# A recommendation tower on one core: a ninth table looked up by matmul in two blocks, and four moves in the order of the work around it

## What was changed

Table 20 becomes a ninth looked-up table, but only in blocks 2 and 3; in the other blocks it is gathered as before. In those two blocks its four gathers and four transposes go, and 16 matmuls and one one-hot per block come. It is loaded after the first layer's weights, rounded and split during the first gram of block 0. The first layer's weights are rounded in three chunks between the first three groups of block 0's second gram. In each block the dense part of the layer's second half no longer waits for the low halves of z (`zT_lo`) of the second tile. In the last block a part of the tile layers is moved ahead of the wait for z, and the last quarter of the first tile's first layer ahead of the last gram. To make room, w3 and b2 are loaded later into the place of the raw weights, and h2 lies in `gramsT`.

```diff
+    NINTH, NINTH_BLOCKS = 20, [2, 3]
+    ONEHOT = [f for group in LOOKUPS for f in group] + [NINTH]
...
+    def filled_of(g, s):
+        return [f for f in GROUPS[g] if not (f == NINTH and s in NINTH_BLOCKS)]
...
+    def hots_of(s):
+        return NO + (s in NINTH_BLOCKS)
...
# SyncE
             for c, at, row, n in W1Z_RUNS:
                 sp.dma_start(w1z_raw[c][at:at + n, :], w1[row:row + n, :]).then_inc(w1z_loaded, 16)
+            sp.wait_ge(lo_ready, ROWS_PLACES + 1)
+            load_table(NO)
             spread_ids(1, 1)
...
# TensorE, lookups between gram groups
-                parts = [(k, n) for k in range(t * NO // 2, (t + 1) * NO // 2) for n in range(4)]
+                parts = [(k, n) for k in range(t * HALF, HALF if t == 0 else hots_of(s + 1)) for n in range(4)]
+                share = -(-len(parts) // GP)
...
-                    for k, n in parts[2 * (g - 1):2 * g if g < GP - 1 else len(parts)]:
+                    for k, n in parts[share * (g - 1):share * g if g < GP - 1 else len(parts)]:
...
# TensorE, start of a block
+                    pe.wait_ge(zT_lo_ready, s * 2 - 1)
+                    layer1_dense(before, 1)
                     pe.wait_ge(zT_lo_ready, s * 2)
-                    layer1_dense(before, 1)
...
# TensorE, last block
-                    tile_dense(phase, 0)
                     rows_fill(s, 1, 3)
+                    tile_dense(phase, 0, 0)
+                    tile_dense(phase, 0, 1)
+                    wait_drained(pe, s, ROWT[1][DENSE_GROUP])
+                    tile_dense(phase, 1, 1)
                     z_fill(s, 0)
                     next_layer1(s - 1)
-                    wait_drained(pe, s, ROWT[1][DENSE_GROUP])
-                    tile_dense(phase, 1)
+                    tile_dense(phase, 1, 0)
                     first_tile_layer1(0)
                     first_tile_layer1(1)
                     rows_fill(s, 1, 4)
                     rows_fill(s, 1, 5)
                     first_tile_layer1(2)
+                    first_tile_layer1(3)
                     features_ready(s, 1)
                     gram(s, phase, 1, range(GP))
-                    first_tile_layer1(3)
                     tile_layer2(0, 0)
...
# ScalarE
                 for g in groups:
                     drain_gram(s, t, g)
+                    if s == 0 and t == 1 and g < ZC:
+                        high_w1z(g)
...
-                else:
-                    high_w1z()
-                drain_grams(s, 0, range(GP))
+                drain_grams(s, 0, range(0, 4))
+                if not mlp:
+                    high_table(NO)
+                drain_grams(s, 0, range(4, GP))
+                if not mlp:
+                    act.wait_ge(lo_ready, NT)
...
# VectorE
                 build(s + 1, 1)
+                build(s + 1, 2)
                 if not mlp:
-                    low_w1z()
-                build(s + 1, 2)
+                    split(NO)
...
                 build(s + 1, 6)
-                build(s + 1, 7)
+                if not mlp:
+                    for c in range(ZC):
+                        low_w1z(c)
+                for k in range(7, hots_of(s + 1)):
+                    build(s + 1, k)
```

More of the change, by code:

```diff
@@ L67, in dlrm_tower @@
     PARTS = [[0, 1, 2], [3], [4], [5]]
+    def filled_of(g, s):
+        return [f for f in GROUPS[g] if not (f == NINTH and s in NINTH_BLOCKS)]
     def gathers_of(s, t, part):
-        return [f for g in PARTS[part] for f in GROUPS[g] if f != NF and not by_row(s, t, f)]
+        return [f for g in PARTS[part] for f in filled_of(g, s) if f != NF and not by_row(s, t, f)]
     def gathers_until(s, t, part):
@@ L75, in dlrm_tower @@
     DENSE_SLOT = SLOTS.index(NF)
-    NG, NO = len(GATHERED), len(ONEHOT)
-    NT = NO + 1
+    NG, NT = len(GATHERED), len(ONEHOT)
+    NO, NI = NT - 1, NT + 1
     ROWS = tables[ONEHOT[0]].shape[0]
@@ L83, in dlrm_tower, with hot, groups_of, pair @@
     NL = len(LOOKUPS)
-    AT = [sum(len(x) for x in LOOKUPS[:g]) for g in range(NL)]
+    LOOKUPS = LOOKUPS + [[NINTH]]
+    AT = [sum(len(x) for x in LOOKUPS[:g]) for g in range(NL + 1)]
     HOTS = 2
     HALF = NO // 2
+    def hots_of(s):
+        return NO + (s in NINTH_BLOCKS)
+    def hot(s, k):
+        return sum(hots_of(u) for u in range(s)) + k
+    def groups_of(s):
+        return NL + (s in NINTH_BLOCKS)
+    def pair(s, g):
+        return sum(groups_of(u) for u in range(s)) + g
     assert AT[NL // 2] == HALF
@@ L116, in dlrm_tower @@
     assert QG * 4 * GC <= 512
-    assert sorted(ONEHOT + SLOTS) == list(range(F)) and all(tables[f].shape[0] == ROWS for f in ONEHOT)
+    assert sorted(ONEHOT[:NO] + SLOTS) == list(range(F)) and all(tables[f].shape[0] == ROWS for f in ONEHOT)
     ROWT = [[("rows", t, g) for g in range(len(GROUPS))] for t in range(2)]
@@ L148, in dlrm_tower @@
         ident16 = sb("ident16", [P, P], fp16)
-        table_hi = sb("table_hi", [RP, NO, CH, D], f32r)
-        table_lo = sb("table_lo", [RP, NO, CH, D], f32r)
-        ids_all = sb("ids_all", [P, NL, 2, SB], fp16)
+        table_hi = sb("table_hi", [RP, NT, CH, D], f32r)
+        table_lo = sb("table_lo", [RP, NT, CH, D], f32r)
+        ids_all = sb("ids_all", [P, NT, SB], fp16)
         onehot = sb("onehot", [RP, HOTS, CH, SB], f32r)
@@ L166, in dlrm_tower @@
         h1 = sb("h1", [P, N1 // P, SB], fp32)
-        h2 = sb("h2", [P, 2, N2], fp32)
+        h2 = gram_sb[:, 1].rearrange("p f q -> p (f q)")[:, 0:2 * N2].rearrange("p (t n) -> p t n", t=2)
+        head = sb("head", [P, 2, N2], fp32)
+        w3_rows, b2_rows = head[:, 0], head[:, 1]
         w1z_raw = [h1[0:ZK, 0:2, :].rearrange("p a b -> p (a b)"), h1[0:ZK, 2:4, :].rearrange("p a b -> p (a b)"),
-                   h2[0:ZK, :, :].rearrange("p a b -> p (a b)")]
+                   head[0:ZK, :, :].rearrange("p a b -> p (a b)")]
         y = sb("y", [P, TILES], fp32)
@@ L180, in dlrm_tower @@
                         place(gram_sb[:, :, :, :].rearrange("p a f q -> p (a f q)"), 0)])
-        assert len(table_raw) == NO and DENSE_SLOT * D >= ROWS_PLACES * CH * D
+        table_raw.append(table_raw[ROWS_PLACES])
+        assert len(table_raw) == NT and DENSE_SLOT * D >= ROWS_PLACES * CH * D
         w1z_hi = sb("w1z_hi", [ZK, ZC, N1], f32r)
@@ L210, in dlrm_tower @@
         gather_ids_loaded = sem("gather_ids_loaded")
-        table_loaded = [sem(f"table_loaded{k}") for k in range(NO)]
+        table_loaded = [sem(f"table_loaded{k}") for k in range(NT)]
         w1z_loaded = sem("w1z_loaded")
@@ L214, in dlrm_tower @@
         weights_loaded = sem("weights_loaded")
+        head_loaded = sem("head_loaded")
         rows_gathered = [[sem(f"rows_gathered{i}_{part}") for part in range(len(PARTS))] for i in range(2)]
@@ L270, in ids_half_of @@
         def ids_half_of(half):
-            return ids_all[0:RP, half * NL // 2:(half + 1) * NL // 2].rearrange("p g j c -> p (g j) c")
+            return ids_all[0:RP, half * HALF:(half + 1) * HALF + half]
         def spreads_until(s):
@@ L307, in load_dense, with load_table @@
                 sp.dma_start(rows[:, t, DENSE_SLOT, :], dense_v[:, tile, :]).then_inc(dense_loaded[t], 16)
-            for k, f in enumerate(ONEHOT):
-                rows_v = tables[f].rearrange("(p k) d -> p k d", k=CH)
+            def load_table(k):
+                rows_v = tables[ONEHOT[k]].rearrange("(p k) d -> p k d", k=CH)
+                sp.dma_start(table_raw[k][0:RS], rows_v[0:RS]).then_inc(table_loaded[k], 16)
+                sp.dma_start(table_raw[k][RS:RP], rows_v[RS:RP]).then_inc(table_loaded[k], 16)
+            for k in range(NO):
                 if k == ROWS_PLACES:
@@ L320, in _ @@
             sp.wait_ge(ids_ready, 1)
-            sp.dma_start(ids_dram, ids_rows[0:SUPER * NT, :]).then_inc(ids_stored, 16)
+            sp.dma_start(ids_dram, ids_rows[0:SUPER * NI, :]).then_inc(ids_stored, 16)
             sp.wait_ge(ids_stored, 16)
             def spread_ids(u, half):
-                sp.wait_ge(onehot_built, (u - 1) * NO + (half + 1) * HALF)
-                row = ids_dram[u * NT + half * HALF:u * NT + (half + 1) * HALF, :]
+                sp.wait_ge(onehot_built, hot(u - 1, HALF) if half == 0 else hot(u, 0))
+                row = ids_dram[u * NI + half * HALF:u * NI + (half + 1) * HALF + half, :]
                 if first_tile(u % RING) == 0:
-                    sp.dma_start(ids_half_of(half), bass.AP(row.tensor, row.offset, [[0, RP], [SB, HALF], [1, SB]])).then_inc(ids_spread[half], 16)
+                    sp.dma_start(ids_half_of(half), bass.AP(row.tensor, row.offset, [[0, RP], [SB, HALF + half], [1, SB]])).then_inc(ids_spread[half], 16)
                 else:
@@ L332, in spread_ids @@
                         sp.dma_start(ids_half_of(half)[:, :, (1 - t) * P:(2 - t) * P],
-                                     bass.AP(row.tensor, row.offset + t * P, [[0, RP], [SB, HALF], [1, P]])).then_inc(ids_spread[half], 16)
```

(100 more changed lines are left out.)

33 lines of the change are left out of this document (13 added, 20 removed).

## What the kernel has to compute

```python
e = jnp.stack([tbl_0[ids[:, 0]], ..., tbl_25[ids[:, 25]]], axis=1)      # 2048 x 26 x 128
combined = jnp.concatenate([e, r_dense_x[:, None, :]], axis=1)          # 2048 x 27 x 128
interact = jnp.einsum('bfd,bgd->bfg', combined, combined)
z = interact[:, _TRIU_I, _TRIU_J]                                       # the 351 pairs i < j
h = jnp.concatenate([z, r_dense_x], axis=1)                             # 2048 x 479
h = jnp.maximum(h @ W_top1 + b_top1, 0.0)                               # 512
h = jnp.maximum(h @ W_top2 + b_top2, 0.0)                               # 256
y = h @ W_top3
```

## Baseline

| | before |
|---|---|
| time, median of 3 runs | 392.74 us (391.58 to 394.54) |
| the profiled execution: its time, its span | 392.79 us, 390.7 us |
| PE (TensorE matmul) busy | 364.4 us, 93% |
| POOL (GpSimd) busy | 279.3 us, 71% |
| ACT (ScalarE) busy | 240.3 us, 62% |
| DVE (VectorE) busy | 211.3 us, 54% |

### One profiled run, no edit

The page is one execution under the profiler, slowest core; times in us unless marked ns, Lnnn a source line. Parts: engine busy times, 40 slices in busy tenths (PEclk is TensorE's granted clock), DMA queues, the critical chain, the costliest instruction groups (busy, mean ns, idle before and its releaser), DMA issues. The chain is left out here.

```text
span 390.7 us, 9335 instructions
## 1 busy us (share of the span) xinstructions
PE 364.4 (93%) x2910; PEld 348.0 (89%) x2910; DVE 211.3 (54%) x791; ACT 240.3 (62%) x713; POOL 279.3 (71%) x290
## 2 busy tenths in 40 slices
PE   2987698999999999999999999999999999999987
PEld 1876697989898998989998998989999898989885
DVE  7997347454474446463464447573664545740344
ACT  4653467656767566656667557665767557657562
POOL 5887777777777777777777777777777777777500
PEclk9999599999999999999999999999999999999999
DMA  8964623122132322223323232132323124122100
GB/s 207 251 154 113 181 56 89 50 70 76 51 89 57 83 57 66 72 57 62 78 58 89 50 90 57 50 89 56 83 56 90 50 56 95 50 55 55 48 2 1
DMA packets 23434, 30.24 MB, mean 77 GB/s; under 512 B 12722, under 2 KB 16378, under 8 KB 23385
## 3 DMA queue, kind: packets, MB, share of 16 engines
q0 software_dynamic: 9056, 18.56, 19.7%
q1 hardware_dynamic: 14329, 11.09, 10.6%
HBM read 29.59 MB, written 0.05 MB: 76 GB/s over the span
## 5 line engine op out<-in xcount | busy, mean ns | idle before, releaser
L399 POOL DMA_INDIRECT rows<-in_tbl,gather_ids x283 | 278.5, 984 | 88.5 <-issue 85.4
L709 ACT ACTIVATE gram_sb<-gramp 27x104 f32<-27x104 f32 x488 | 121.6, 249 | 73.0 <-PE gramp L505 66.3
L890 DVE TENSOR_SCALAR onehot<-ids_all 125x256 fp32r<-125x256 f16 x512 | 130.0, 315 | 63.9 <-PE lookp L449 59.5
L505 PE MATMUL gramp<-features 128*123 128x104 f32 x992 | 124.6, 271 | 7.0 <-ACT gram_sb L709 3.0
L505 PEld LDWEIGHTS gramp<-features 128*123 128x123 f32 x992 | 118.0, 190 | 9.3 <-issue 5.7
L449 PE MATMUL lookp<-onehot,table_hi 125*128 125x256 f32 x512 | 80.1, 298 | 3.9 <-DVE onehot L890 3.9
L449 PE MATMUL lookp<-onehot,table_lo 125*128 125x256 f32 x512 | 76.5, 293 | 0.0
L449 PEld LDWEIGHTS lookp<-onehot,table_hi 125*128 125x128 f32 x512 | 67.4, 195 | 6.4 <-DVE onehot L890 6.4
L449 PEld LDWEIGHTS lookp<-onehot,table_lo 125*128 125x128 f32 x512 | 66.9, 194 | 0.0
L901 DVE STREAM_TRANSPOSE gram_sb<-gram_sb 128x832 f32<-128x832 f32 (+2 forms) x18 | 17.1, 948 | 62.4 <-issue 43.9
L709 ACT ACTIVATE features<-fillp 128x512 f32<-128x512 f32 (+1 forms) x64 | 34.6, 546 | 7.4 <-PE fillp L476 7.0
(11 more groups left out here) (82 smaller groups left out, 237.7 us busy)
## 6 DMA issues: line engine op xcount, KB each, us to landing
rows_by_row<-in_tbl SPq DMA_DIRECT2D x640, 0.5 KB
rows<-in_tbl,gather_ids POOLq DMA_INDIRECT x283, 2.6
ids_all<-ids_dram SPq DMA_DIRECT2D x8, 250.0 KB
features<-in_tbl SPq DMA_DIRECT2D x4, 448.0 KB
ids_all<-ids_dram SPq DMA_DIRECT2D x12, 125.0 KB
rows<-in_r_dense_x SPq DMA_DIRECT2D x16, 64.0 KB
rows<-in_tbl SPq DMA_DIRECT2D x2, 448.0 KB
w_sb<-in_W_top SPq DMA_DIRECT2D x1, 512.0 KB
```

The lines of the kernel that those rows point to most:

```text
L399: pool.indirect_dma_start(rows[:, t, SLOTS.index(f), :], None, tables[f], bass.IndirectOffsetOnAxis(ap=gather_ids[:, s * 2 + t, f:f + 1], ...
L505: last = pe.matmul(bank[0:GW, q * 4 * GC:(q + 1) * 4 * GC], quad.rearrange("d j f -> d (j f)")[:, 0:GW], quad[:, :, 0:GC], start=True, sto ...
L709: return act.activation(o, i, ACT.Copy)
L890: last = dve.tensor_scalar(onehot[:, k % HOTS, c, :], ids_all[0:RP, g, j, :], float(c), None, ALU.is_equal)
```

## Measured

Change in run time: +0.98%.

The changed kernel takes 397.36 us (median of 4 runs, 394.02 to 398.64), the kernel before beside it 392.78 us (4 runs). The ratio is 1.0098 with a 95% interval of 1.007 to 1.0125: slower by about 1%, outside the range that was given. The profiled execution took 397.5 us with a span of 395.7 us, against a span of 390.7 us before.

A forecast was written before the change was run, and what follows sets the result against it. TensorE's own work was taken to bound the kernel, GpSimd's gathers close behind. Terms: 3.7 - 3.0 - 1.5 - 2.4 - 0.4 = -3.6 us, so 389.1 us, 8 times in 10 between 386.0 and 392.3.

The forecast's parts named there:

- The way in which I said it could end slower: Block 0's first gram: ninth table lands late behind the weights, ScalarE stalls it 3 us, half clock stays; 393.5 us or more.
- the reading that TensorE sets the pace: Whole span: TensorE, 93% busy, hardly waits for GpSimd's 283 gathers at 1.29 us each, which follow close behind.
- The terms other than the ninth table: Gains of 3.0 (weights stall), 1.5 (clock), 2.4 (low halves of z) and 0.4 us (last block).
- The 3.03 us stall of TensorE behind the rounding of the first layer's weights: Block 0: this TensorE wait goes entirely, 3.0 us gained.
- the clock: Around the weights stall: granted clock still falls to 0.50 but is back one or two us sooner, 1.5 us gained.
- The ninth table: Two blocks: 16 lookup matmuls each cost 4.1 us, less about 0.4 for four transposes; about 3.7 us lost.
- the four fewer gathers: GpSimd: 5.2 us less gathering lets TensorE gain up to about 5 us before gathers bind at the end.
- The hidden wait for the low halves of z at the start of each layer: Block 1 and later blocks: a wait of about 0.60 us each is hidden, 2.4 us gained.
- The reordered last block: Last block: layer moved ahead of the gram fills a 0.77 us wait, less what is uncovered behind it; 0.4 us gained.

## Review

### Why the prediction was wrong

I forecast 389.1 us, 3.6 us faster, with TensorE's own work setting the pace and GpSimd's gathers of table rows close behind. The kernel takes 397.36 us against 392.78 us, slower by 1%. Two steps failed: the sum put the waits for SyncE's transfers at nothing, and it took TensorE's savings as savings of the whole, although the gathers hardly left room for them.

**The main cause is an engine that the sum left out: SyncE's queue.** The sum weighed TensorE against GpSimd. But SyncE, which fetches table 9's rows one at a time at 0.39 us each, issues nearly without a pause from 46 to 325 us, and in the same queue it hands out the ids from which the next block's one-hots are built. The change adds to that queue a table load, a spread of ids that takes 5.76 us to issue and not 2.50, and two late weight loads. The ids for the second half of block 7's lookups land at 332.69 us, where they landed at 328.47. TensorE, which starts the gram around those lookups 0.8 us sooner than before, waits 3.53 us and then works at half clock until about 340 us, which costs another 2.5 us: 5.51 us lost on balance in that stretch of a span that grew by 5.0. With this one transfer issued ahead of the row fetches the changed kernel takes 392.28 us, its profiled span is 389.3 and not 395.7 us, and the wait is gone. The kernel before, with SyncE held up by 7.66 us of extra fetches at that place, shows a 6.09 us wait and takes 401.63 us, 8.4 us more than without them. The same early transfer in the kernel before changes nothing (393.09 against 393.2 us).

**The way in which I said it could end slower named the wrong transfer.** I feared that the ninth table would land late and hold up the first gram. It didn't: that gram runs without a wait. What came late was a transfer of the same queue 290 us further on.

**Even without that loss, the forecast 3.6 us would not have come.** With the ids early the kernel is 0.6 us faster than before, within the measurement (ratio 0.9986, 0.9964 to 1.0009). What failed is the reading that TensorE sets the pace. The terms other than the ninth table add up to 7.3 us gained. With these changes alone (ids early, the ninth table looked up in no block) the kernel took 394.96 us, 2.1 us more than before. GpSimd issued its 283 gathers without a pause, from 4.4 to 369.4 us where the kernel before had 4.2 to 367.7, and TensorE waited 11.4 us for them, where it had waited 1.9. Why the gathers end 1.7 us later stays open. By terms:

- *The 3.03 us stall of TensorE behind the rounding of the first layer's weights, and the clock, forecast at 3.0 + 1.5 us gained.* The stall went, and the clock stayed full at 39 us, where it had been at 0.50. TensorE was 5.64 us ahead at the start of block 0's second transposes (52.43 against 58.07 us), more than forecast. It couldn't keep it. It now reached the rows of the second tile before the gathers had landed, waited 1.33 and 0.63 us, and worked at clock 0.50 from 57.9 to 63 us: 5.15 us of work that takes 2.75 us at full clock. It waited for gathers again in block 1 (0.64 and 0.75 us). At block 1's gram it was 1.06 us ahead. I had read GpSimd's slack at the end of the span, where four fewer gathers had already helped. In blocks 0 and 1 none has been saved yet. Nor is the full clock at 39 us a sure effect of the change: in both traces without the ninth table, where the weights are rounded as late, it was at 0.50 there (39 to 41 us), and full at 57.9.
- *The ninth table, forecast to cost 3.7 us.* Its direct price was about right: the two stretches that hold its matmuls (from block 1's gram to block 3's) grew by 1.36 and 1.40 us, where the next two, without them, shrank by 0.91 and 0.72, so it costs about 4.4 us there. But it is not a net cost: with the ids early, taking it out made the kernel 2.7 us slower (394.96 against 392.28 us), because TensorE then waits 11.4 us for gathers and not 5.5. The forecast had the four fewer gathers only lift a bound, by up to about 5 us, and gave them no gain of their own; in truth the gathers did bind, in every block from 0 to 6, and four fewer of them let the last one start 4.3 us sooner (365.1 against 369.4 us).

**The hidden wait for the low halves of z at the start of each layer, forecast at 2.4 us gained,** came out as said or a little better where nothing else bound: the waits at the layer are gone, and a block without the ninth table takes 0.7 to 0.9 us less (43.80 against 44.52 us from block 4's gram to block 5's).

**The reordered last block (layers moved ahead of the last gram), forecast at 0.4 us gained, lost about 0.3.** From block 7's gram to the end it takes 37.3 us against 37.0. The waits of 0.83 and 0.77 us are gone, but waits of 0.43, 0.30 and 0.23 us came in, and the layer quarter that used to stand behind the last gram no longer covers the drain: TensorE waits 1.18 us there and not 0.49.

What was not tried is which of the additions to SyncE's queue weighs most; the timeline gives 1.65 us by the first row fetches, about another 1 us with the late loads of w3 and b2, and 3.56 us at block 6. Nor was an execution of 394.02 us of the changed kernel traced. Its mean clock was 0.996 against 0.982 and 0.983 in the others, which fits an execution without a fall of the clock, but that is only argued.

### What to carry to other kernels

Count an engine that only issues DMAs as an engine: lay out its queue over the whole span, number of issues times the time of one, and look which small transfer stands behind a long batch. The page's busy shares don't show it. What is put in such a queue early is paid by the transfer with the least slack, here 290 us later; moving that transfer ahead of the batch cost nothing here (393.09 against 393.2 us in the kernel before). And where two engines run level, time gained on one at the start lasts only as far as the other's slack at that point, so relief for the second engine must come before the gain.

### What the runs showed of the hardware that was not expected

Issuing one 512-byte row fetch whose address comes from a register takes SyncE 0.39 us in every batch (64 in 25.0 us, with the loading of the row numbers into registers), where the same size from a fixed address took 0.29 us (26 in 7.66 us). A wait of 3.53 us of TensorE cost 2.5 us more behind it, since the granted clock had fallen to half in it; behind two shorter waits (1.33 and 0.63 us) half clock cost 2.4 us from 57.9 us on. And with 13 extra fetches in SyncE's queue four executions of one program took 393.67 to 399.49 us; that the wider spread comes from standing close to such a wait is only argued.
